# A graph-convolution kernel: the short tile's sum split into five parts, and the next layer's projections moved inside a dense target

## The diff under test

In the six hops that sum tile 24 as a dense target, its projection and blocks 0 to 4 come behind target 14, blocks 5 to 9, 10 to 14 and 15 to 19 behind targets 15, 16 and 17, and blocks 20 to 24 where the whole sum stood. PSUM bank 6 is kept for it in these hops, and the dense targets rotate over four banks instead of five. In the hops with k = 0 of layers 0 and 1, the projections of the next layer that stood behind dense target i are issued inside dense target i + 1, ahead of its blocks 6, 12 and 18, and ScalarE and VectorE empty them behind the gathered tiles of that place.

```diff
--- before.py
+++ after.py
@@ -68,8 +68,10 @@
 LONGER = {2: 5, 4: 8, 5: 10, 7: 13, 8: 15, 10: 18, 12: 20, 14: 23, 15: 25, 17: 28, 18: 30}
 LAST = {2: 2, 4: 5, 6: 7, 8: 10, 10: 13, 12: 15, 14: 18, 16: 20, 17: 22, 18: 25}
 LAG = 3
+TAILED = {14: 5, 15: 10, 16: 15, 17: 20}
 LATER = (0, 2, 5, 9, 10, 15)
 AHEAD = 9
+APART = (6, 12, 18)
 BEHIND_P = {6: (4, 5), 7: (6,)}
 KEYED = {("V", 0, 3, 5): 0, ("V", 0, 3, 15): 1}
 BEHIND_V = {3: (0, 1), 5: (2, 3), 6: (4, 5), 7: (6,), 19: (7,), 21: (8,), 23: (9,), 24: (10,)}
@@ -131,14 +133,19 @@
             steps = FIRST if (L, k) == (0, 2) else LONGER if (L, k) in LONG else LAST if (L, k) == (2, 0) else STEPS
             for i, t in enumerate(dense(L, k)):
                 if L == 0:
-                    if i + 1 < len(dense(L, k)):
+                    if i + 1 < TD:
                         out.append(("S", 0, k, dense(L, k)[i + 1]))
-                    elif k > 0:
+                    elif i + 1 == len(dense(L, k)) and k > 0:
                         out.append(("S", 0, k - 1, DENSE[0]))
                     out += [("S", 0, k, tile_of(st)) for st in sequence(L, k)[at:steps.get(i, at)] if st % GV == 0]
+                    if i == min(TAILED) - 1 and (L, k) not in LONG:
+                        out.append(("S", 0, k, NT - 1))
                 out.append(("P", L, k, t))
+                late = []
                 if k == 0 and L < 2:
-                    out += [("P", L + 1, 3, c) for c in fresh]
+                    late = [("P", L + 1, 3, c) for c in fresh]
+                    if i == TD - 1:
+                        out, late = out + late, []
                     fresh = done[turned:]
                     out += [("T", L + 1, c) for c in fresh]
                     turned = len(done)
@@ -149,6 +156,7 @@
                         out.append(("P", L, k, tile_of(s)))
                         done.append(tile_of(s))
                 at = steps.get(i, at)
+                out += late
         if L < 2:
             out += [("P", L + 1, 3, c) for c in fresh]
             out += [(*what, c) for what in (("T", L + 1), ("P", L + 1, 3)) for c in done[turned:]]
@@ -613,8 +621,11 @@
                 b = PAIRED[t]
             elif (L, k, t) == (0, 2, 0) or k < 3 and t not in dense(L, k):
                 b = 7
+            elif k < 3 and t == NT - 1:
+                b = 6
+                free.append(free.pop(free.index(b)))
             else:
-                b = next(i for i in free if not few or i < 5)
+                b = next(i for i in free if (not few or i < 5) and (i < 6 or k == 3 or (L, k) in LONG))
                 free.remove(b)
                 free.append(b)
             bank_of[e] = b
@@ -1320,6 +1331,24 @@
                                    stop=last_step(st), skip_group_check=True)
                 mm.then_inc(S["s_ps" if last_step(st) else "s_gm"], 1)
 
+            def tail_blocks(L, k, first, last):
+
+                e = pe_no[(L, k, NT - 1)]
+                acc, src = PB[e], V[vbuf[(L, k + 1)]]
+                if first == 0:
+                    if L == 0:
+                        pe.wait_ge(S["s_pm"], s_no[(L, k, NT - 1)] + 1)
+                    else:
+                        emptied(p_of[user[e]])
+                        tail(L, k, acc)
+                    if (L, k) == (0, 1):
+                        pe.wait_ge(S["s_at"], len(DENSE))
+                for a in range(first, last):
+                    pe.matmul(acc[0:HALF, 0:F], AT[:, a, TC:TC + HALF], src[:, a, 0:F], start=False, stop=False,
+                              skip_group_check=True)
+                    pe.matmul(acc[HALF:P, 0:F], AT[:, a, TC:TC + HALF], src[:, a, F:512], start=False,
+                              stop=(a == NT - 2), skip_group_check=True)
+
             def work(it, within={}):
 
                 if it[0] == "G":
@@ -1358,9 +1387,9 @@
                     if t == NT - 2:
                         turned()
                     return
-                if L == 0:
+                if L == 0 and (k == 3 or t < NT - 1):
                     pe.wait_ge(S["s_pm"], s_no[(L, k, t)] + 1)
-                elif e in user:
+                elif e in user and (k == 3 or t < NT - 1):
                     emptied(p_of[user[e]])
                 if (L, k, t) == (0, 1, 0):
                     pe.wait_ge(S["s_ev"], NG)
@@ -1371,19 +1400,14 @@
                 elif k == 3:
                     pe.wait_ge(S["s_tl"], t_no[(L, t)] + 1)
                 acc = PB[e]
-                if L > 0:
+                if L > 0 and (k == 3 or t < NT - 1):
                     mm = tail(L, k, acc) if t == NT - 1 else project(L, k, t, acc)
                 if k < 3 and t == NT - 1:
                     src = V[vbuf[(L, k + 1)]]
-                    if (L, k) == (0, 1):
-                        pe.wait_ge(S["s_at"], len(DENSE))
-                    for a in range(NT - 1):
-                        for other in within.get(a, ()):
+                    for place in sorted(within):
+                        for other in within[place]:
                             work(other)
-                        pe.matmul(acc[0:HALF, 0:F], AT[:, a, TC:TC + HALF], src[:, a, 0:F], start=False, stop=False,
-                                  skip_group_check=True)
-                        pe.matmul(acc[HALF:P, 0:F], AT[:, a, TC:TC + HALF], src[:, a, F:512], start=False,
-                                  stop=(a == NT - 2), skip_group_check=True)
+                    tail_blocks(L, k, max(TAILED.values()), NT - 1)
                     mm = pe.matmul(acc[0:HALF, 0:F], AT[:, NT - 1, TC:TC + HALF], src[:, NT - 1, 0:F], start=False,
                                    stop=True, skip_group_check=True)
                 elif k < 3:
@@ -1424,24 +1448,32 @@
                     pe.matmul(CB[0:1, 131:132], onesf[:, 0:1], chk[:, 22:23], start=True,
                               stop=True).then_inc(S["s_pk"], 1)
 
-            within, starts, hop_over = {}, [], False
+            within, starts, hop_over, apart, reached = {}, [], False, 0, 0
             for it in SCHED:
                 k, t = (3, it[2]) if it[0] == "T" else it[2:]
                 if it[0] == "P" and k < 3:
                     hop_over = k == 0 and t == order[(it[1], 0)][-1]
+                    reached = t if t in dense(it[1], k) else reached
                 if k == 3 and it[1] == 0 and t >= AHEAD:
                     within.setdefault(t - AHEAD, []).append(it)
                 elif k == 3 and it[1] > 0 and hop_over:
                     within.setdefault(LATER[sum(map(len, within.values()))], []).append(it)
+                elif it[0] == "P" and k == 3 and it[1] > 0 and reached < TD - 1:
+                    within.setdefault(APART[apart], []).append(it)
+                    apart += 1
                 elif it[0] == "S":
                     place = MID_G if starts else LEAD if it[1:] == (0, 2, DENSE[1]) else MID_D
                     starts.append(it)
                     within.setdefault(place, []).append(it)
-                elif it[0] == "P" and (starts or (k, t) == (2, 0)):
+                elif it[0] == "P" and k < 3 and t in dense(it[1], k) and (starts or apart or (k, t) == (2, 0)):
                     work(it, within)
-                    within, starts = {}, []
+                    within, starts, apart = {}, [], 0
                 elif it[:3] != ("P", 0, 3) or t >= 6:
                     work(it)
+                if it[0] == "P" and k < 3 and t in TAILED and (it[1], k) not in LONG:
+                    ends = [0, *TAILED.values()]
+                    at = list(TAILED).index(t)
+                    tail_blocks(it[1], k, ends[at], ends[at + 1])
                 if it[:3] == ("P", 0, 3):
                     for gi in BEHIND_P.get(t, ()):
                         build(gi)
```

## What the kernel has to compute

```python
norm = dis[row] * dis[col]                       # dis = deg ** -0.5, or 0
def _tagconv(x, src, dst, norm, W, b):           # K = 3
    out, h = x @ W[0], x
    for k in range(1, K + 1):
        h = segment_sum(norm[:, None] * h[src], dst, num_segments=3125)
        out = out + h @ W[k]
    return out + b
h = relu(_tagconv(x, ..., W1, b1)); h = relu(_tagconv(h, ..., W2, b2))
y = _layernorm(x + _tagconv(h, ..., W3, b3), axis=-1)
```

## Where the time went without the edit

| | |
|---|---|
| median of three runs | 1607.09 us (1604.52 to 1621.45) |
| the profiled execution | 1615.88 us, span 1614.1 us, granted TensorE clock 0.91 |
| TensorE busy | 1345.8 us (83%) in 7413 multiplications |
| VectorE, ScalarE, GpSimd busy | 630.1 us (39%), 395.4 us (24%), 843.8 us (52%) |
| chain of waits | TensorE 72%, "issue" 13%, another core or an unknown queue 7%, VectorE 4%, ScalarE 3% |
| waits of the dense multiplications (L1405) put down to "issue" | 96.8 us in 105 gaps, 2.4 us the longest |

### Its profile

The page is one execution under the profiler, slowest core; times in us unless marked ns, Lnnn a source line. Parts: engine busy times, 40 slices in busy tenths (PEclk is TensorE's granted clock), DMA queues, the critical chain, the costliest instruction groups (busy, mean ns, idle before and its releaser), DMA issues.

```text
span 1614.1 us, 19518 instructions
## 1 busy us (share of the span) xinstructions
PE 1345.8 (83%) x7413; PEld 621.0 (38%) x7413; DVE 630.1 (39%) x1552; ACT 395.4 (24%) x916; POOL 843.8 (52%) x937
## 2 busy tenths in 40 slices
PE   5787878689948889599979978798789969996987
PEld 4444434234413334144424433244334424442433
DVE  7754433233414345232423333354323313342544
ACT  7554543222212223011111111122111101111221
POOL 8645554555254642566366545452556356636652
PEclk8999989799978999799979998899889979997998
DMA  4322322333233442333243323342333233323442
GB/s 161 115 84 81 92 84 79 103 101 99 67 99 96 118 102 69 91 113 116 77 121 108 101 81 104 96 121 79 98 90 108 86 90 114 112 74 116 132 118 67
DMA packets 110070, 160.05 MB, mean 99 GB/s; under 512 B 43719, under 2 KB 82225, under 8 KB 109970
## 3 DMA queue, kind: packets, MB, share of 16 engines
q0 software_dynamic: 40480, 110.54, 24.0%
q1 hardware_dynamic: 69416, 48.13, 9.9%
q10 hardware_dynamic: 74, 0.05, 0.0%
HBM read 120.51 MB, written 32.10 MB: 95 GB/s over the span
## 4 chain that ended last, share of the span: by engine, by line
PE 72%; issue 13%; another core or an unknown queue 7%; DVE 4%; ACT 3%; POOL 1%; DMA 0%; POOLq 0%; DVEq 0%; ACTq 0%
PE pb L1405 52%; PE pb L1266 6%; PE pb L1319 4%; PE pb L1268 3%; PE pb L1161 2%; PE pb L1285 2%; PE pb L1410 1%; PE pb L1291 1%; ACT A L1010 1%; PE pb L1383 1%; DVE stat L1632 1%; ACT t L1120 1%; ACT pb L977 1%; DVE pb L1789 1%
## 5 line engine op out<-in xcount | busy, mean ns | idle before, releaser
L942 POOL DMA_INDIRECT GB<-vh,KS x837 | 802.3, 959 | 727.9 <-issue 230.9
L1405 PE MATMUL pb<-V,A 128*128 128x512 f16 x4104 | 1020.3, 394 | 104.8 <-issue 96.8
L1405 PEld LDWEIGHTS pb<-V,A 128*128 128x128 fp8e4 x4104 | 401.9, 100 | 600.1 <-issue 204.1
L1789 DVE SCALAR_TENSOR_TENSOR pb<-pb,cst,t 128x256 f32<-128x256 f32 (+1 forms) x200 | 97.6, 488 | 574.2 <-ACT t L1120 411.3
L1120 ACT ACTIVATE t<-pb,cst 128x256 f32<-128x256 f32 (+1 forms) x224 | 105.0, 469 | 605.5 <-remote 353.6
L1266 PE MATMUL pb<-Whl,gT 128*128 128x512 f16 x384 | 142.5, 398 | 12.4 <-issue 10.5
L1761 DVE SCALAR_TENSOR_TENSOR V<-V,pb 128x256 f16<-128x256 f16 (+1 forms) x200 | 83.8, 421 | 87.0 <-ACT V L1090 64.8
L1268 PE MATMUL pb<-Whl,gT 128*128 128x256 f16 x384 | 108.5, 283 | 11.0 <-issue 10.7
L1090 ACT ACTIVATE V<-pb 128x256 f16<-128x256 f32 (+1 forms) x200 | 76.0, 383 | 145.8 <-DVE pb L1789 119.0
L1319 PE MATMUL pb<-GB,SG 128*32 128x512 f16 x900 | 73.3, 387 | 36.2 <-ACT pb L977 27.3
L1794 DVE SCALAR_TENSOR_TENSOR w<-bb,cst,t 128x256 f32<-128x256 f32 (+1 forms) x50 | 24.2, 483 | 173.4 <-ACT t L1120 139.6
(11 more groups left out here) (227 smaller groups left out, 698.7 us busy)
## 6 DMA issues: line engine op xcount, KB each, us to landing
vh<-V SPq DMA_DIRECT2D x216, 128.0 KB
GB<-vh,KS POOLq DMA_INDIRECT x837
xr<-in_x SPq DMA_DIRECT2D x24, 128.0 KB
out<-g SPq DMA_DIRECT2D x24, 128.0 KB
xr<-in_W SPq DMA_DIRECT2D x22, 128.0 KB
V<-in_xt SPq DMA_DIRECT2D x5, 512.0 KB, 5.2
gT<-w SPq DMA_TRANSPOSE x46
V<-in_xt SPq DMA_DIRECT2D x1, 640.0 KB, 4.3
```

Source lines behind the costliest of these rows:

```text
L942: pool.indirect_dma_start(GB[:, slot, :], None, vh[vbuf[(L, k + 1)]][:, :], bass.IndirectOffsetOnAxis(ap=KS[:, p:p + 1], axis=0))\
L1405: mm = pe.matmul(acc[:, :], A8[:, a, t * P:(t + 1) * P], src[:, a, :], start=False, stop=(n == NT - 1), skip_group_check=True)
L1789: dve.scalar_tensor_tensor(hi, hi, cst[0:r, 1, t:t + 1], lt, ALU.mult, ALU.add).then_inc(S["s_d1"], 1)
```

## Timing with the edit

The kernel now needs 1.6% more time.

| | before | after |
|---|---|---|
| median of ten runs | 1614.52 us (1604.52 to 1622.21) | 1641.04 us (1633.26 to 1658.72) |
| ratio, 95% interval | | 1.0165 (1.0126 to 1.0205) |
| span of the profiled execution | 1614.1 us | 1641.5 us |
| granted TensorE clock in it | 0.91 | 0.903 |
| TensorE busy, multiplications | 1345.8 us, 7413 | 1359.9 us, 7413 |

What follows compares the result with a forecast made beforehand. It took TensorE to bound the changed stages (busy 83% of the span, 72% of the chain). Crossings +4, end +2.5, projections −1 made about +5 us: 1612 us, range 1598 to 1623, with 0.85 chance of within 1%.

Steps and rivals of the forecast that it cites:

- That is moved, not saved.: Short tile's sum: four parts of five blocks, 2.2 us per hop, go ahead of target 18's end, with no gain.
- a way to become faster: TensorE's "issue" gaps shrink as dense bursts of short instructions are spread: 20 us, giving 1590 us; chance 0.08 faster by over 1%.
- The crossings: Four more short-tile visits, two 64/128-column crossings each at about 0.1 us: 0.8 us per hop, 5 over six; +4, part hiding.
- The end: Last hop: the end hangs on VectorE after target 18, which ends 2.2 us later plus crossings; about 2.5 us lost.
- The turn of a hop: Between hops: the last gathered tile comes about 1 us later, still in time for TensorE; nothing gained.
- The projections: Next layer's projections moved into the next dense target: real data waits are 1.9 us, so 0 to 2 us saved.

## Review

### Why the prediction was wrong

**The main cause.** While GpSimd issues a row of twelve indirect fetches of rows of V, TensorE carries out about 150 instructions (multiplications and weight loads) and then gets only single, late ones until about 17 us after the first fetch. The change put parts of the short tile (the last 53 nodes), each twenty multiplications and weight loads in 0.6 us, behind dense targets 15 and 16, inside such a row. They used up these instructions before dense work that would have kept TensorE busy, so it stood nearly idle for longer, and its clock fell behind that: in one hop TensorE was busy for 1.08 of 3.83 us, where the kernel before was busy for 1.53 of 3.15, and the granted clock of the step from the end of target 16 to the end of target 17 was 0.75 instead of 1.00. Over six hops that step grew by 22.8 us, 18.2 of them beyond the part that was added there, out of the 27.4 us by which the profiled execution became longer. By an estimate from the granted clock up to 15 of the 18.2 us are work done at 1.2 GHz: the six steps had 34.1 us at that level, and 3.4 before. The longer row of late instructions costs without the clock too: with the parts alone the clock of this step stayed at 1.00 in four hops, and it still took 10.6 to 10.8 us, against 7.4 to 7.8 with only the projections moved. With the parts alone the kernel took 1.0139 times the time of before (1.0065 to 1.0212); with two parts of ten blocks inside the row of fetches 1.0186 (1.0129 to 1.0243); with four parts of five, all outside it, 1.0066 (1.0034 to 1.0097).

**"That is moved, not saved."** This step of the prediction failed. It priced the 20 blocks that go ahead of the end of target 18 by their time at full speed, 2.2 us a hop, and took them to cost the same wherever they stand in TensorE's queue; that a move could lengthen a wait, and the clock fall behind it, had no term in its sum. What it put at nothing measured 18.2 us over the six hops. The trace of before already showed single dense multiplications trickling in behind target 16 in each of these hops, for some 2 to 4 us, and the prediction named these gaps only as a way to become faster, if bursts of short instructions were spread out. Spreading them did the reverse, since the spread parts landed in the stretch where instructions are scarce. There a block is priced by its instructions: four of them, as many as two dense multiplications with their weight loads, for 0.11 us of work instead of 0.43.

**The crossings.** The prediction priced the changes between weights of 64 and of 128 columns, two for each of four more visits to the short tile, at 0.8 us a hop; measured 1.0: in hop (2, 2) the steps behind targets 14 to 17 grew by 1.21, 0.77, 0.77 and 0.77 us, the late instructions left out (in the step from 16 to 17 this is taken from its neighbours), and the turn of the hop shrank by 2.51. The price held; that a part of it would hide, so that the sum took 4 us instead of 5, did not. In the run with all parts outside the row of fetches it is, with the end, most of what remained: 1.0066 is 10.5 us, where 6 for the crossings and 2.7 for the end were to be expected.

**The end.** The prediction gave 2.5 us because in the last hop VectorE works almost without a gap through three tiles from target 18 to the end. In the changed kernel its chain reads

```profile
1629.56 0.48 DVE L1869 SCALAR_TENSOR_TENSOR g<-pb,cst,t 128x256 f32<-128x256 f32 x1 [4.65 <-ACT t L1131]
...
1637.52 0.16 DVE L1891 SCALAR_TENSOR_TENSOR lnb<-lnb 128x1 f32<-128x1 f32 x1
```

8.1 us from target 18's first operation to the end of the last, as in the kernel before (1602.39 to 1610.51). Target 18's delay went through to the end in full: from the start of its last multiplication to the kernel's end took 12.88 us against 12.64, though 20 blocks had gone ahead. This step held.

**The turn of a hop.** Forecast: the last gathered tile is still in time for the next hop, so nothing is gained there and nothing lost. The time from the end of target 18 to the end of the next hop's target 0 fell from 10.96 to 8.45 us in four hops, which is the 2.2 us of moved blocks and the moved projection. This held.

**The projections.** Forecast for moving the next layer's projections inside a dense target: 0 to 2 us saved. This step failed too. Measured alone, they cost: 1.0063 (1.0026 to 1.0100), 10 us of 1593. Why is open. In that run the dense multiplications waited 22.6 us for ScalarE's scaling of a started bank, against 5.1 in the kernel before, and ScalarE takes its work in the order of the schedule, in which the projections' emptying now stands ahead of that scaling. But the changed kernel showed only 8.0 us of this wait, and a kernel without the move 10.4 us, and the trace with 22.6 us is of an execution 14 us above its median, so the size is not settled.

What makes the instructions scarce is not shown either. Spreading the gather steps took the late instructions away from behind target 16 (the step fell to 7.3 to 7.6 us), so they belong to the fetches; whether the fetches' DMA traffic, GpSimd's issuing, the recording of the instructions or something else holds them back, no run here tells. The profile page's list of DMA queues has an instruction queue that moved 1.00 MB in 61 packets, 16 KB each, of about 1 us. In the trace of the kernel before, its packets start about every 255 multiplications and weight loads of TensorE. The late instructions do not wait for these packets: in hop (2, 2) before, packets started at 1266.09 and 1288.99 us, while the late instructions came from 1272.65 to 1275.80, and in none of the six hops was a packet of either instruction queue under way between the first late instruction and 17.0 us after the first fetch. The Trainium skill's page "Runtime: NRT & Kernel Launch" says, under "Instruction fetch mechanics", that an engine's sequencer fetches its program through a DMA queue of its own in 16 KiB blocks while it executes, and that the cost of crossing a block is mostly hidden. The size of the packets agrees with this, and these gaps do not speak against the cost being hidden.

### What to carry to other kernels

Gaps put down to "issue" in which single instructions trickle in were here a place where TensorE got only a limited number of instructions: look at what another engine does from their beginning to their end, and count the instructions up to them. In such a stretch work was priced by its instructions rather than by its time, so small multiplications should stand outside it and large ones inside; look at the granted clock behind it as well, since a longer stretch can cost more there than in itself; moving a piece whose full-speed time is known may cost several times that time. Interleaving small pieces between large ones is no gain where the engine had no wait to fill, and each visit has its price in crossings.

### What the runs showed of the hardware

That TensorE gets a limited number of instructions during a row of indirect fetches on GpSimd was not expected: about 150 from the first of twelve fetches, with multiplications and weight loads counted in one hop of four kernels as 151, 154, 170 and 147, and then 3 to 18 more until 17.0 us after the first fetch. In the kernel before, 19 of the 20 rows of twelve fetches had such waits, and 5 of the 30 rows of six to nine; no packet of an instruction queue was under way in the waits of the six hops. The clock adds to it: behind a stretch with TensorE busy 1.08 of 3.83 us the next dense target ran partly at 1.2 GHz (the granted clock of the step was 0.75), behind one with 1.53 of 3.15 it stayed at 1.00. That low activity brings the slower of two clock levels is what the Trainium skill's page "TensorE: Matmul & The Clock Gate" describes in its Part 1, and these rows agree with it.
